# A macaron block on one core: table work placed in other steps, own tiles ahead of the states

**Trace summary.** One profiled execution on the slowest core, in us unless ns is written; L12 is line 12 of the kernel. 1 busy time (PEld: TensorE's weight loads), 2 busy tenths in 40 slices (PEclk: granted clock), 3 DMA queues, 4 the chain that ended last, 5 costly groups with the idle time before them and its releaser, 6 DMA issues. The chain is left out here.

```text
span 947.2 us, 22947 instructions
## 1 busy us (share of the span) xinstructions
PE 844.4 (89%) x8896; PEld 552.8 (58%) x8896; DVE 618.7 (65%) x1183; ACT 589.7 (62%) x1749; POOL 506.2 (53%) x239
## 2 busy tenths in 40 slices
PE   4799999999889897789996878999999999999866
PEld 2476666667465555455565634666667666665642
DVE  3689787978597979452053048787767667687621
ACT  1477878778767675423421205888778787878642
POOL 4988676767566663030000009986767586676400
PEclk9999999999999999779997989999999999999987
DMA  6133321212111111003629701211212112111100
GB/s 206 49 88 88 112 57 24 46 35 46 23 35 24 35 24 34 1 12 82 170 81 289 259 12 34 57 46 24 47 35 46 35 34 46 24 46 24 35 24 32
DMA packets 55551, 57.29 MB, mean 60 GB/s; under 512 B 5226, under 2 KB 40468, under 8 KB 55188
## 3 DMA queue, kind: packets, MB, share of 16 engines
q1 hardware_dynamic: 55444, 55.84, 22.6%
HBM read 27.25 MB, written 3.41 MB: 32 GB/s over the span
## 5 line engine op out<-in xcount | busy, mean ns | idle before, releaser
L922 POOL TENSOR_TENSOR arena<-arena 128x1024 f32<-128x1024 f32 x64 | 151.0, 2360 | 154.9 <-DVE arena L801 154.0
L929 POOL TENSOR_TENSOR rn<-smax,exp_half 128x16 f32<-128x16 f32 x64 | 186.9, 2920 | 22.2 <-DVE smax L840 19.4
L739 ACT ACTIVATE arena<-bank,mx 128x128 f32<-128x128 f32 x512 | 180.5, 402 | 2.3 <-DVE mx L810 2.2
L704 ACT ACTIVATE arena<-bank 128x512 f32<-128x512 f32 x128 | 77.0, 602 | 137.9 <-DVE arena L801 137.8
L365 POOL TENSOR_TENSOR rstd<-vare,exp_half 128x4 f32<-128x4 f32 x28 | 28.7, 1028 | 240.8 <-DVE vare L359 240.8
L937 POOL TENSOR_TENSOR arena<-arena,rn 128x1024 f32<-128x1024 f32 x64 | 128.4, 2006 | 5.0
L739 ACT ACTIVATION_READ_ACCUMULATOR arena<-bank,mx 128x1 f32 x512 | 124.7, 244 | 0.0
L799 DVE TENSOR_TENSOR arena<-bank,arena 128x512 f32<-128x512 f32 x128 | 87.4, 683 | 16.3 <-PE bank L472 15.4
L822 DVE TENSOR_TENSOR arena<-arena,rsum 128x512 f32<-128x512 f32 x128 | 96.5, 795 | 2.2
L810 DVE TENSOR_REDUCE mx<-bank 128x4 f32<-128x512 f32 x128 | 82.1, 683 | 23.4 <-PE bank L528 22.3
L413 PE MATMUL bank<-arena,w 128*128 128x512 f32 (+1 forms) x192 | 88.6, 610 | 0.8 <-DVE arena L376 0.8
(11 more groups left out here) (167 smaller groups left out, 1490.9 us busy)
## 6 DMA issues: line engine op xcount, KB each, us to landing
vk<-vk SPq DMA_DIRECT2D x128, 128.0 KB, 2.3
arena<-kpad SPq DMA_DIRECT2D x32, 512.0 KB, 7.3
arena<-xa SPq DMA_DIRECT2D x32, 128.0 KB, 2.4
arena<-xb SPq DMA_DIRECT2D x32, 128.0 KB, 2.3
arena<-in_wqkv SPq DMA_DIRECT2D x4, 768.0 KB, 4.9
rotd<-arena SPq DMA_DIRECT2D x1, 2048.0 KB, 8.5
arena<-rotd SPq DMA_DIRECT2D x1, 2048.0 KB, 9.0
x_main<-in_x SPq DMA_DIRECT2D x4, 256.0 KB, 3.8
```

The lines of the kernel that those rows point to most:

```text
L704: act.activation(sq[t % 2][:, at:at + INNER], bk[:, :], ACT.Square).then_inc(s_to, 1)
L739: last = act.activation(prob[:, r, j, :], SC[r][:, j * P:(j + 1) * P], ACT.Exp, bias=mx[:, 4 * r + j:4 * r + j + 1], accum_out=esum[:, t % ...
L922: pool.tensor_tensor(t1[t % 2], t1[t % 2], t2[t % 2], ALU.add).then_inc(s_add, 1)
L929: pool.tensor_tensor(rn[:, :], smax[:, t % 2, :], exp_half[:, :], ALU.pow).then_inc(s_rn, 1)
```

**Timings so far.**

| | before |
|---|---|
| median of three runs | 951.07 us |
| the profiled execution | 948.96 us, span 947.2 us, granted clock 0.959 |
| TensorE (PE) busy | 844.4 us, 89% |
| VectorE (DVE) busy | 618.7 us, 65% |
| ScalarE (ACT) busy | 589.7 us, 62% |
| GpSimd (POOL) busy | 506.2 us, 53% |

**Computes.**

```python
# x: (2, 1024, 128); _L0_ffn_ref is two layers of local attention (8 heads of 64, window 64) and a gated MLP
def _layer(x, ...):
    q, k, v = split(shift_token(x) @ wqkv)
    q, k = rotary_xpos(l2norm(q) * qs, l2norm(k) * ksc)
    x = x + local_attention(q, k, v) @ wo
    h = layernorm(shift_token(x)) * lg + lb
    a, g = split(h @ w1 + b1)
    return x + (a * gelu(g)) @ w2 + b2

def _L0_attn_ref(x, ...):                     # the mixer
    x, z = split(in_proj(x))
    x = silu(causal_conv4(x) + conv_b)        # 256 channels
    # K[h, l] = 2 Re sum_n C dB exp(dt A l), 16 states a channel; a convolution over 1024 tokens
    x = (fft_conv(x, K) + D_skip * x) * silu(z)
    return x @ out_proj

x = x + 0.5 * _L0_ffn_ref(_layernorm(x))
x = x + _L0_attn_ref(_layernorm(x))
x = x + 0.5 * _L0_ffn_ref(_layernorm(x))
```

**Change tried.** The pieces of the table get other places in the arena and are computed in steps 18 to 33, one operation a step and three in the steps with an MLP chunk, there ahead of the gates; the coefficients move from steps 22 to 26 to steps 14 to 17, and the sine from the fourth MLP chunk to the second. The norms of the mixer's chunks 0 and 1 move into steps 32 and 33. In ScalarE's program the value copy goes ahead of both squares, and the load of the exponential's table goes behind the next step's key copy. In the mixer the kernel's matmuls come first, two own tiles go ahead of the state transposes, four more among and behind the states; ScalarE makes all copies of the transposed powers; the scan runs in two halves of the groups, the first between the second and third block of states; six banks hold own tiles, and the ring of Toeplitz matrices has 11 slots. The rotary table is read back one layer at a time.

```diff
-PIECE_OPS = {27: 2, 28: 2, 30: 2, 31: 2, 32: 4, 33: 3, 34: 3, 35: 6}
-AHEAD = 3
-TRING = 13
+PIECE_OPS = {k: 3 if k % 4 == 1 else 1 for k in range(18, 34)}
+TRING = 11
...
 (macaron_act, step k)
                     key_copy(k - 2)
-                if live(k):
-                    square(k, QB, 0, s_rq, s_sqq)
+                    if ups_at(k - 1) is not None and not (m == 0 and k == 14):
+                        act.activation(spare[:, 1:2], spare[:, 0:1], ACT.Exp)
+                if m == 0 and k == 33:
+                    norm_square(act, MIX_N[0], QB, xcols(xa, 0))
+                    norm_square(act, MIX_N[1], KB, xcols(xa, 1))
...
                 if live(k - 1):
                     value_copy(k - 1)
                 if live(k):
+                    square(k, QB, 0, s_rq, s_sqq)
                     square(k, KB, INNER, s_rk, s_sqk)
...
 (macaron_dve, step k)
-                if ups_at(k) is not None:
-                    gate_blocks(dve, c0 + ups_at(k))
                 if m == 0:
-                    for _ in range(0 if k < 3 or ups_at(k) is not None else 2 if k < 9 else 1):
+                    for _ in range(0 if k < 3 else 2 if k < 9 else 3 if ups_at(k) is not None else 1):
...
-                    if k == 22:
+                    if k == 14:
                         spread_powers(dve)
-                    elif k == 23:
-                        coefficients(dve, 0)
...
+                    elif 15 <= k <= 17:
+                        coefficients(dve, k - 15)
                     for _ in range(PIECE_OPS.get(k, 0)):
                         table_op(dve, piece)
                         piece += 1
+                if ups_at(k) is not None:
+                    gate_blocks(dve, c0 + ups_at(k))
...
 (mixer_pe: behind the kernel's matmuls, chunk 7's norm and MLP, and the projections)
+            own_tile(0)
+            own_tile(1)
+            pe.wait_ge(s_fin, LCHUNKS)
+            v_transposes(0)
+            v_transposes(1)
+            pe.wait_ge(s_silu, 8)
+            for n in range(VUNITS):
+                if n + 2 < VUNITS:
+                    v_transposes(n + 2)
+                states(n)
+                if n < 4:
+                    project_in(12 + n)
+                elif n in (8, 12):
+                    pe.wait_ge(s_silu, 4 * CHUNKS)
+                    own_tile(n // 4)
+            pe.wait_ge(s_ve, VUNITS)
+            own_tile(4)
+            own_tile(5)
+            pe.wait_ge(s_ur, GR // GC)
             for q in range(GR // 4):
-                pe.wait_ge(s_r, q // 4 + 1)
...
+                far_tiles(q)
+                if 1 <= q < 3:
+                    own_tile(q + 5)
                 if q:
                     to_tokens(q - 1)
...
 (mixer_dve: own_states(b) also multiplies by the coefficients; scan(hf) runs over half the groups)
+            for hf in range(2):
+                own_states(2 * hf)
+                own_states(2 * hf + 1)
+                scan(hf)
```

More of the change, by code:

```diff
@@ L49 @@
 NTV = len(TV)
-PIECES = ((0, 0), (0, 1), (0, 2), (1, 1), (1, 2), (0, 3), (1, 0), (1, 3))
-PIECE_OPS = {27: 2, 28: 2, 30: 2, 31: 2, 32: 4, 33: 3, 34: 3, 35: 6}
+PIECES = tuple((c, at) for c in range(2) for at in range(4))
+PIECE_OPS = {k: 3 if k % 4 == 1 else 1 for k in range(18, 34)}
 POWER_STEPS = 20
-AHEAD = 3
-TRING = 13
+TRING = 11
 VRING = 4
@@ L140, in build, with powers @@
         sqf = take(2, CHUNK)
[L142 to L145, removed]
+        ROT_AT, QKV_AT = XT_AT, XT_AT + DEPTH * T
+        HS_AT, SQ_AT = E_AT + 3 * GC * P, E_AT + 3 * GC * P + T
+        block_at = lambda at: arena[:, at:at + GC * P].rearrange("p (a b) -> p a b", a=GC)
+        e_t = [block_at(at) for at in (E_AT, E_AT + GC * P, E_AT + 2 * GC * P, ROT_AT, ROT_AT + GC * P, QKV_AT,
+                                       HS_AT, HS_AT + GC * P)]
+        def powers(c, g):
+            return e_t[4 * c + g // GC][:, g % GC, :]
+        vring = [arena[:, SQ_AT + i * CHUNK:SQ_AT + (i + 1) * CHUNK].rearrange("p (a b) -> p a b", a=4)
+                 for i in range(VRING)]
+        toep = [block_at(at) for at in (SQ_AT + 2 * GC * P, ROT_AT + T, ROT_AT + T + GC * P, QKV_AT + GC * P,
+                                        QKV_AT + 2 * GC * P, WT_AT, QKV_AT + 3 * GC * P,
+                                        XS_AT, XS_AT + GC * P, XS_AT + 2 * GC * P, XS_AT + 3 * GC * P)]
+        take = carver(V_AT, XS_AT)
         x_tok = take(DIN // 2, 4, TILES)
[L147 to L150, removed]
         xs = vk.rearrange("p (a b c) -> p a b c", a=2, b=TILES)
@@ L155, in build @@
         w_t = take(2, GR, NTV)
-        ust = take(2, GR, TILES)
+        ust = take(4, 2, GC, TILES)
         sh = take(2, GR, TILES)
@@ L200, in build @@
         take = carver(XT_AT, WT_AT)
-        rot = take(2, DEPTH, SEQ_TILES, 2, DH)
-        rot_a, rot_b = rot[:, 0], rot[:, 1]
+        rot = take(DEPTH, 2, SEQ_TILES, 2, DH)
+        rot_a, rot_b = rot[:, :, 0], rot[:, :, 1]
         wqkv = take(DEPTH, 3 * INNER)
@@ L226, in build @@
         s_rotd = sem("s_rotd")
+        s_rotr = [sem(f"s_rotr{l}") for l in range(DEPTH)]
         s_init = sem("s_init")
@@ L619, in ups @@
                     pe.wait_ge(s_w2, 32 * DEPTH)
-                pe.wait_ge(s_yn, inner_norm(m, c) + 1)
+                pe.wait_ge(s_yn, MIX_N[1] + 1 if m == 0 and c == LCHUNKS - 2 else inner_norm(m, c) + 1)
                 for f in HB_ORDER:
@@ L678, in macaron_pe @@
                     context(k - 3, k)
+                if m == 0 and k == 32:
+                    pe.wait_ge(s_sqq, RUN)
+                    pe.wait_ge(s_sqk, RUN)
+                    pe.wait_ge(s_mac, 2)
+                    norm_center(pe, MIX_N[0], QB, main(0))
+                    norm_center(pe, MIX_N[1], KB, main(1))
+                if m == 0 and k == 33:
+                    norm_spread(pe, MIX_N[0], QB)
+                    norm_spread(pe, MIX_N[1], KB)
                 if ups_at(k) is not None:
@@ L747, in gelus @@
                 gelu_blocks(act, c0 + c)
-                if m == 0 and c == 3:
+                if m == 0 and c == 1:
                     wf = w_t.rearrange("p c g t -> p c (g t)")
@@ L881, in macaron_dve @@
                     row_max(k - 2)
+                if m == 0 and k == 33:
+                    norm_vare(dve, MIX_N[0], QB)
+                    norm_vare(dve, MIX_N[1], KB)
                 if live(k):
@@ L948, in macaron_pool @@
                     norm_pow(pool, norm_at(m, k)[0])
+                if m == 0 and k == 33:
+                    norm_pow(pool, MIX_N[0])
+                    norm_pow(pool, MIX_N[1])
                 if live(k):
@@ L1131, in table_op @@
             if op == 0:
[L1132 to L1137, removed]
+                if n in (3, 4):
+                    dve.wait_ge(s_rk, TILES)
+                    dve.wait_ge(s_rotd, 16)
+                elif n >= 5:
+                    dve.wait_ge(s_v, (TILES, TILES + 8, RUN)[n - 5])
                 dve.tensor_tensor(o4, left(0), right(c), ALU.mult)
@@ L1156, in rotary, with unit, unit_bank, x_bank @@
             last.then_inc(s_rotl[l], 1)
[L1159 to L1164, removed]
+        def unit(i):
+            if i < X_FIRST:
+                return i, 2
+            if i < X_FIRST + 2 * CHUNKS:
+                return divmod(i - X_FIRST, 2)
+            if i < 3 * CHUNKS:
+                return i - 2 * CHUNKS, 2
+            return i - 3 * CHUNKS, 3
+        def unit_bank(i):
+            return bank[(4, 5, 0, 1)[i % 4]] if i < X_FIRST + 2 * CHUNKS else bank[4 + i % 2]
+        def x_bank(j):
+            return (bank[3], bank[7])[j % 2]
         def v_unit(n):
@@ L1169, in v_unit, with project_in @@
             return b, c, half
+        OWN = [bank[i] for i in (2, 3, 4, 5, 6, 7)]
         def mixer_pe(pe):
             last_c = LCHUNKS - 1
[L1173 to L1194, removed]
-                    pe.wait_ge(s_yn, MIX_N[c] + 1)
-                if u > 1:
-                    pe.wait_ge(s_silu, u - 1)
-                bk = bank[4 + u % 2]
+            def project_in(i):
+                c, e = unit(i)
+                if i < X_FIRST or (i < X_FIRST + 2 * CHUNKS and e == 0):
+                    pe.wait_ge(s_yn, MIX_N[c] + 1)
+                if i >= X_FIRST + 2 * CHUNKS:
+                    pe.wait_ge(s_silu, i - 1)
+                elif i > 3:
+                    pe.wait_ge(s_silu, i - 3)
+                bk = unit_bank(i)
                 at = col(c)
@@ L1207, in project_in, with x_to_tokens @@
                 last.then_inc(s_in, 1)
[L1209 to L1215, removed]
-                last.then_inc(s_xt, 1)
[L1218 to L1227, removed]
+            def x_to_tokens(j):
+                c, e = divmod(j, 2)
+                pe.wait_ge(s_silu, X_FIRST + j + 1)
+                if j > 1:
+                    pe.wait_ge(s_xe, j - 1)
+                for i in range(4):
+                    last = pe.transpose(x_bank(j)[:, i * P:(i + 1) * P], xs[:, e, 4 * c + i, :], ident)
```

(150 more changed lines are left out.)

127 lines of the change are left out of this document (48 added, 79 removed).

**Forecast.** It took TensorE as nearly full in attention steps, VectorE as limiting the drain, and the scan as holding TensorE in the mixer. Terms 12 + 12 - 3 = 21 us gave 930 us, range 914 to 943.

**After the run.** Faster: a run takes 3.6% less time than it did.

The changed kernel takes 918.97 us (median, 914.59 to 922.40) beside 950.81 us; the ratio is 0.9644 (95% interval 0.9579 to 0.9709). The profiled execution took 922.40 us, span 920.5 us. First the page of the changed kernel: busy us and share by engine, then TensorE's windows that answer to the earlier trace rows.

A forecast was written before the change was run, and what follows sets the result against it.

The forecast's parts named there:

- Drain and start of the mixer: End of the first half: table operations leaving steps 32 to 35 save 12 us, with norms pulled forward filling gaps.
- 3 for filler: Last feed-forward chunk: it loses filler work behind its norm, costing 3 us.
- two waits and 2 us of one step: Make-up of the 12 us: waits of 6.53 us and 3.17 us, plus about 2 us at step 32.
- The 6.53 us ahead of the last probability transposes: TensorE's wait in the drain, put down to three table operations; counted as removed with them.
- The norms pulled forward: Drain: these norms were to fill what the gates leave open; no separate size given.
- The full steps, counted as even: Attention steps taking the table work: its added VectorE time and the value copies' gain cancel, so no change.
- some 7.5 us more: VectorE in full steps: 31.89 us busy in 40 grows by this per four steps, to about 39.
- the value copies' gain: Full steps: value copies put ahead of the squares take away part of 6.3 us of waits.
- 8 us for the scan: Mixer: TensorE's 10.26 us scan wait shrinks, first half running under state matmuls, own tiles filling the rest; 8 us gained.
- 2 for earlier transfers: Mixer: transfers that start earlier gain 2 us.
- 2 for the clock: Mixer: the clock no longer falls in the scan's gap, gaining 2 us.
- The way to a slower kernel: Sixteen steps: VectorE becomes the limit beside GpSimd, 2.2 us more a step, 35 us; slower by over 1% 0.05.

**Why the prediction was right in direction and range, and where its sum was off.**

930 us with 914 to 943 were forecast; 918.97 us came, a gain of 32 us where 21 were summed. The main cause is the table work, the vector engine's 24 operations on the powers exp(dt A l): 16 of them had stood in the last four steps of the first half, at TensorE's expense. With all 24 put back to their old steps the changed kernel took 931.15 us; the matmuls that make the convolution's kernel then waited 8.65 us for the last operations and took 5.53 us instead of 3.68 behind the wait, and the stretch from the last token tile to the first transpose of the mixer's x grew from 74.7 to 87.4 us (90.1 us before the change). So without the early table the other changes shorten this stretch by 2.7 us only; what the early table gives without them was not run.

Term by term the forecast has 9, 0 and 12 us where the traces show 15.4, 5.2 and 4.8. The misses of +6.4, +5.2 and -7.2 us make up for each other in part: that the sum came so near is luck.

*Drain and start of the mixer, 12 us counted less 3 for filler (other work for TensorE behind the last chunk's norm) lost: measured 15.4 us.* The direction was right, the term too small, and its make-up partly wrong. TensorE's windows of this stretch, the kernel before first:

```profile
353.95:444.03 90.08, 73.00 (x594) 46.86 (x593) 52.40 (x73) 36.53 (x94) 17.39 (x10) 0.89 0.07 15
```

```profile
348.50:423.25 74.75, 66.48 (x590) 42.40 (x589) 34.73 (x58) 34.30 (x92) 17.57 (x10) 0.95 0.29 74
```

Idle time falls from 17.1 to 8.3 us, and TensorE's busy time by 6.5 us, at a granted clock of 0.95 for 0.89 and with 1.7 us (estimate) of its work moved behind the stretch. The forecast's 12 us were two waits and 2 us of one step; for the clock it counted nothing here. The loss of filler never came: TensorE waited 0.37 us for the chunk's norm there, and from 400 to 420 us it was busy 19.54 of 20 us at a granted clock of 1.00 (2.4 GHz), where 15.78 at 0.82, a mean between the two levels, stood before. The 6.53 us ahead of the last probability transposes did not go with the table, as forecast: the change leaves three operations in that step. 3.00 us are left, with the table early or late, as these three only had to go ahead of the gates, into the wait for the gelus. The norms pulled forward were credited with filling the drain; put back, the kernel took 919.80 us, so they gave nothing measurable.

*The full steps, counted as even: measured 5.2 us faster over the first half's steps.* A full step is one of the attention layers, where TensorE is busy nearly all the time. The forecast let the table's price there cancel against the value copies' gain. In steps 18 to 21, which had no table operation before and have six now, that held: 42.75 us before, 42.94 us after, with VectorE busy 39.39 us for 33.34 (some 7.5 us more were forecast):

```profile
199.92:242.67 42.75, 42.10 (x427) 27.57 (x426) 33.34 (x64) 33.60 (x104) 29.92 (x13) 1.00 0.17 39
```

```profile
207.64:250.58 42.94, 41.77 (x427) 27.69 (x426) 39.39 (x68) 33.75 (x105) 30.94 (x13) 1.00 0.17 38
```

With the table late, the thirteen operations of steps 18 to 26 gone, these nine steps were 2.5 us shorter. The step that failed is that all full steps would be as even: steps 27 to 30, where the old kernel had two table operations in three of four steps, went from 49.6 to 43.2 us. The forecast had seen that value copies would take away waits, but not that they made a large part of these steps' loss: ScalarE's old order let the value copy stand behind a square that waits for VectorE's rotation. With the new order alone, in the old kernel, the four steps took 46.0 us, 3.6 of the 6.4 us, and the kernel 939.84 us instead of 950.58; the trace shows 6.4 us of that between the queries of tile 4 and of the last tile. The two cures overlap: with the table spread to one operation a step, the old order left these four steps at 43.6 us. ScalarE's total wait for that rotation shows it, the kernel before first, then the changed one, from 40 to 360 us:

```profile
ACT arena L704 <- DVE arena L801: 59.6, 44, 4.6
```

```profile
ACT vk L738 <- PE bank L489: 32.4, 22, 2.4
ACT arena L722 <- DVE arena L821: 15.2, 27, 1.4
```

ScalarE still waits, but now for TensorE's values, and the copy is done before TensorE needs its bank.

*The mixer's second part, 8 us for the scan, 2 for earlier transfers and 2 for the clock: measured 4.8 us.* The wait of 10.26 us for the scan, VectorE's pass of the states from tile to tile, did vanish, but the forecast took that for the gain. Two things came in its place. TensorE has 7.1 us of waits among own tiles (the matmuls with the Toeplitz matrices) and states that the profile gives no releaser for, and the clock did not stay up as counted: 0.83 was granted from 470 to 500 us, 0.57 from 478 to 482 and 0.50 from 489 to 492, behind the two longest of these waits (500 to 520 us had 0.79 before and have 1.00 now). And the halves of the scan were the wrong reason: with both behind the states the kernel took 921.39 us, with a wait of 2.44 us. What matters is that own tiles go early, as they free slots of the Toeplitz ring: with four of them behind the states TensorE waited 11.6 us for the ring, whose matrices arrive one each 1.8 us, and the kernel took 932.63 us. That figure is what the place is worth inside the new mixer, not the gain over the old one, which wove own tiles and far tiles (the matmuls with the states that came in).

*The way to a slower kernel*, 965 us by the forecast, was VectorE at its limit beside GpSimd. The collision is real, as this timeline of the changed kernel shows, but it does not add up in a chain that TensorE waits for, as steps 18 to 21 stayed even:

```profile
348.33 1.90 POOL L957 TENSOR_TENSOR arena<-arena,rn 128x1024 f32<-128x1024 f32 x1
348.53 2.85 DVE L842 TENSOR_TENSOR arena<-arena,rsum 128x512 f32<-128x512 f32 x2
```

The pair of multiplications takes 1.29 us where GpSimd is idle (at 385.35 us of the same kernel). The Trainium skill's page "SBUF — State Buffer", section "SBUF: two separate sides", says that a GpSimd instruction that reads SBUF and a VectorE instruction with two SBUF inputs exclude each other for a whole instruction; the 2.85 us agree with that, as the 1.70 us until GpSimd ends and 1.29 make 2.99.

**What to carry to other kernels.**

Side work belongs into steps whose bounding engine is another one, spread at one short instruction a step, and not into the drain, where its engine is on everybody's path. Before pricing side work in a full step, look at what stands in the queues of the other engines behind that engine: here ScalarE's order alone, a copy ahead of a waiting square and a table load, gave 6.4 us in the trace, half of the 12.7 us that the late table cost. With a ring of loads, put the first users where they free slots early, and count the stream's time per slot, not the wait that the trace happens to show.

**What was not expected of the hardware.**

Every step behind an MLP chunk, but for the ones with the sines, became 0.45 us shorter (10.97 to 10.52 us), in the second half too, where no table work exists. The load of ScalarE's function table for the exponential goes behind the key copy there, instead of ahead of the query copy; with ScalarE's order put back the 10.97 us return, and with that order alone in the old kernel the 10.52 us come (the load and the square were not moved apart). The load takes 1.28 us here, and no more loads were needed, 30 over the execution where 35 stood before, and from 40 to 360 us six and five of these lines in both kernels:

```profile
L433 ACT ACT_TABLE_LOAD x6 | 7.7, 1283 | 0.1
L783 ACT ACT_TABLE_LOAD x5 | 6.4, 1283 | 0.1
```

The Trainium skill's page "ScalarE: Activation LUTs", section "Table sets: the hidden batching unit", says that cheap functions such as copy stand in every set, which agrees. It counts about 2.7 us for a load; here the load took 1.28 us and the next activation started 1.30 us behind its start (246.46 and 247.76 us), and the measurement decides.

Of the waits without a releaser, the first long one (2.66 us, until 478.51 us) ends as a stream of Toeplitz matrices of some 290 GB/s runs out, the second (2.88 us, until 489.08) in the middle of the next one and inside a run of matmuls that waits for nothing; in both stretches the DMA record has one packet of the instruction queue beside some 2,700 and 3,400 of the data queue. These rows are of the changed kernel's DMA from 484 to 490 us:

```profile
q1 hardware_dynamic: 3427, 1.73, 110.8%
q8 instruction: 1, 0.02, 1.1%
```

A packet in the window proves little, as the span has 71 of them. The place of the waits says more. Counted in the trace over TensorE's matmuls, weight loads and semaphore instructions, the waits of 0.85, 0.28, 2.66 and 2.88 us end ahead of instructions 8642, 8898, 9154 and 9665, that is 256, 256 and 511 apart. With own tiles 0 to 3 behind the states such waits end ahead of 8898 and 9153, where other own tiles and states stand; with ScalarE's order put back, ahead of 8642, 9154, 9665 and 10177. So 6.7 of the 7.1 us belong to places in TensorE's program that lie multiples of 256 instructions apart (within one), and not to an operation or a tile. That fits waits for the next block of instructions. That the Toeplitz stream makes the blocks late fits, too, but no run changed the stream alone. The Trainium skill's page "Runtime: NRT & Kernel Launch", section "Instruction fetch mechanics", has engines fetch instructions in blocks of 16 KiB, 256 instructions, through DMA; the spacing agrees with that, and so do the 71 packets of 1.16 MB together. It calls the cost of a block mostly hidden; here up to 2.88 us were not.
